# Last two layers of a four-layer transformer: projection, norm, router, experts and last norm in one block by groups of tokens

**Profiler page.** One profiled execution on the slowest core, in us unless ns is written; L12 is line 12 of the kernel. 1 busy time (PEld: TensorE's weight loads), 2 busy tenths in 40 slices (PEclk: granted clock), 3 DMA queues, 4 the chain that ended last, 5 costly groups with the idle time before them and its releaser, 6 DMA issues. The chain is left out here.

```text
span 2897.3 us, 53660 instructions
## 1 busy us (share of the span) xinstructions
PE 2555.9 (88%) x20836; PEld 1536.5 (53%) x20836; DVE 1842.1 (64%) x3378; ACT 1547.6 (53%) x2938; POOL 1198.6 (41%) x1567
## 2 busy tenths in 40 slices
PE   4777799999999999897897699986869999969998
PEld 3555477777777777575565333334322222236666
DVE  7783466777676676684684566654668888832323
ACT  3443566666666665574564366652116777744333
POOL 4571466666666666551441266650013333300000
PEclk6878799999999999999998699996979999979999
DMA  4000201001010010210110210100023000000000
GB/s 143 31 2 1 70 22 26 22 23 26 19 26 24 20 25 5 80 39 12 31 35 12 88 55 33 34 9 2 0 74 101 26 25 26 17 1 1 1 0 14
DMA packets 53674, 86.97 MB, mean 30 GB/s; under 512 B 17871, under 2 KB 23634, under 8 KB 52283
## 3 DMA queue, kind: packets, MB, share of 16 engines
q1 hardware_dynamic: 53436, 83.71, 10.0%
HBM read 46.12 MB, written 7.34 MB: 18 GB/s over the span
## 5 line engine op out<-in xcount | busy, mean ns | idle before, releaser
L1403 POOL TENSOR_TENSOR l_probs<-l_probs,l_row_inv 128x1024 f32<-128x1024 f32 x256 | 481.6, 1902 | 288.9 <-DVE l_row_inv L1514 288.9
L2624 DVE TENSOR_REDUCE l_lowest<-bank 128x1 f32<-128x1024 f32 (+7 forms) x512 | 486.7, 983 | 155.7 <-PE bank L2536 81.3
L2699 ACT ACTIVATE l_probs_T<-bank 128x512 f32<-128x512 f32 (+3 forms) x896 | 439.7, 555 | 267.5 <-PE bank L2554 264.5
L1526 DVE CUSTOM_DVE_ANT_0 l_probs<-bank,l_neg_bias 128x1024 f32<-128x1024 f32 x256 | 303.2, 1222 | 200.5 <-PE bank L1433 200.4
L1597 ACT COPY l_probsT<-bank 128x512 f32<-128x512 f32 x256 | 149.8, 585 | 297.9 <-PE bank L1450 297.9
L1587 ACT ACTIVATE l_probs<-l_probs,l_neg_max 128x1024 f32<-128x1024 f32 x256 | 292.6, 1146 | 13.1 <-DVE l_neg_max L1526 9.6
L2533 PE MATMUL bank<-l_k_rows,l_q_rows 72*128 72x512 bf16 (+2 forms) x896 | 271.4, 376 | 27.2 <-DMA l_q_rows<-l_parts_q 21.5
L2554 PE MATMUL bank<-l_q_rows,l_k_rows 120*128 120x512 bf16 (+3 forms) x896 | 261.9, 362 | 20.4 <-POOL l_q_rows L2459 17.6
L1450 PEld LDWEIGHTS bank<-ident,l_probs 128*128 128x128 f32 x2048 | 219.3, 141 | 102.3 <-POOL l_probs L1403 87.9
L1433 PE MATMUL bank<-l_k,l_q 64*128 64x512 f32 x1024 | 259.3, 625 | 10.4 <-DVEq L48 6.1
L2571 PE MATMUL bank<-l_probs_T,l_v_pair 128*32 128x512 f32 (+3 forms) x1792 | 251.0, 560 | 11.3 <-issue 4.3
(11 more groups left out here) (341 smaller groups left out, 4170.3 us busy)
## 6 DMA issues: line engine op xcount, KB each, us to landing
l_rot_across<-l_rot SPq DMA_DIRECT2D x256, 64.0 KB, 2.0
l_k_rows<-l_parts_k SPq DMA_DIRECT2D x64, 144.0 KB
l_q_rows<-l_parts_q SPq DMA_DIRECT2D x192, 48.0 KB
f1l_v_skewed<-f1l_v SPq DMA_DIRECT2D x64, 130.0 KB, 2.4
f_coef<-in_L_up_weights SPq DMA_DIRECT2D x3, 1536.0 KB, 12.1
f_coef<-in_L_down_weights SPq DMA_DIRECT2D x9, 512.0 KB, 3.8
f_w<-in_L_w SPq DMA_DIRECT2D x2, 2304.0 KB
l_parts_q<-l_parts SPq DMA_DIRECT2D x4, 768.0 KB, 4.4
```

Of the source, the lines that this page charges most:

```text
L1403: nc.gpsimd.tensor_tensor(p, p, rinv[:, u:u + 1].broadcast_to([P, L]), ALU.mult).then_inc(p_full.sem, 1)
L1526: nc.vector.tensor_tensor_reduce(probs[:, n % RING, j, :], slots[j][:, :], nbias[:, odd, j, c0:c0 + L], 1.0, HUGE, ALU.add, ALU.min, nmax[ ...
L2624: v_.tensor_reduce(low[:, j, 0, qt:qt + 1], s_slot[place["scores", p, n] % 2][:, 0:seen(qt)], AX.X, ALU.min).then_inc(s_free, 1)
L2699: nc.scalar.activation(pT[:, slot_of(t - 1, n), c0:c1], ring[bank][:, c0 - half * 512:512], ACT.Exp, scale=-1.0).then_inc(e_full, 1)
```

**Old kernel.**

| what | value |
|---|---|
| median of the runs | 2900.3 us |
| the profiled execution: its own time, its span | 2899.02 us, 2897.3 us |
| busy over the span: TensorE, VectorE, ScalarE, GpSimd | 88%, 64%, 53%, 41% |
| mean granted TensorE clock | 0.931 |
| layer 2: last instruction of the experts' block ends, next block's first transfer is issued | 2133.3 us, 2133.58 us |
| layer 3: last routed matmul's reader on VectorE starts; last store is issued | 2884.01 us; 2891.74 us |
| VectorE, one group: residual add, statistics, their aggregation, epsilon, scaling, copy back | 0.69, 0.87, 0.38, 0.17, 1.11, 0.43 us |
| GpSimd: four 128x512 float32 adds | 5.86 us |
| VectorE in the layer-2 experts, one tile: product with the gates, reduction, add to the residual | 1.23, 1.90, 0.29 us |

**Task.**

```python
def _L2_ffn_ref(x, w_in, w_out, w1, w2, wg, we, gb, eb):   # HIDDEN 256, 2 groups of 4 experts, top 2
    shared = _swiglu(flat @ w_in.T) @ w_out.T
    g_probs = jax.nn.softmax(flat @ wg.T + gb, axis=-1)
    g_idx = jnp.argmax(g_probs, axis=-1)
    e_logits = flat @ we.T + eb
    masked = jnp.where(g_idx[:, None] == egid[None, :], e_logits, -jnp.inf)
    p_expert = jax.nn.softmax(masked, axis=-1) * g_prob
    topv, topi = jax.lax.top_k(p_expert, TOP_K)
    w_se = jnp.zeros((S, NUM_EXPERTS), x.dtype).at[jnp.arange(S)[:, None], topi].add(topv)
    h = _swiglu(flat @ w1.T)                # one hidden layer for all routed experts
    for e in range(NUM_EXPERTS):
        routed = routed + h * w_se[:, e:e + 1] @ w2[e].T
    return (shared + routed).reshape(Bs, Ts, C)

def _L3_ffn_ref(x, w_router, W1, b1, W2, b2, Ws1, bs1, Ws2, bs2):   # D_FF 512, 8 experts, top 2
    probs = jax.nn.softmax(jnp.einsum('btd,ed->bte', x, w_router), axis=-1)
    vals, idx = jax.lax.top_k(probs, TOP_K)
    gates = jnp.sum(jax.nn.one_hot(idx, N_EXPERTS, dtype=x.dtype) * vals[..., None], axis=-2)
    hs = jax.nn.gelu(jnp.einsum('btd,fd->btf', x, Ws1) + bs1)
    acc = jnp.einsum('btf,df->btd', hs, Ws2) + bs2
    h = jax.nn.gelu(jnp.einsum('btd,efd->btef', x, W1) + b1)
    y = jnp.einsum('btef,edf->bted', h, W2) + b2
    return SCALE * (acc + jnp.einsum('bted,bte->btd', y, gates))
...
    x = _layernorm(x + _L2_attn_ref(...), axis=-1)
    x = _layernorm(x + _L2_ffn_ref(...), axis=-1)
    x = _layernorm(x + _L3_attn_ref(...), axis=-1)
    x = _layernorm(x + _L3_ffn_ref(...), axis=-1)
    return x
```

**Patch.** The projection, its norm, the router, the experts and the last norm of a layer become one block, and the loops over batch elements are unrolled. The projection of all groups runs first, with the residual added in place and statistics taken behind each; then groups are scaled, turned and multiplied by the up weights one after another. In layer 3 the shared expert of all four groups comes first, and the router's matmuls stand ahead of the fourth shared unit's down matmuls; the gates are computed on VectorE between the shared adds. Router weights are loaded with the expert weights during attention; router and shared biases are added by VectorE or GpSimd in place of one-row matmuls. In layer 2 the sum over experts moves from a VectorE reduction to adds on GpSimd. The last norm of a group is taken while the next group is computed, and layer 3 stores each group as it is done. In the two local layers, the last group's statistics and scaling come after `product(2)` and inside the first group's turn.

The diff, cut (removed code of the old blocks is shown by the kernel above):

```diff
@@ -2108,18 +2108,19 @@
                     stats_of(STATS_AT[n])
                 if n in SCALE_AT:
                     scale_of(SCALE_AT[n])
-            product(0)
-            product(1)
-            stats_of(NG - 1)
-            product(2)
-            scale_of(NG - 1)
+            for m in range(F1_CHUNKS):
+                product(m)
             for g in range(1, NG):
                 product(F1_CHUNKS * g)
+                if g == 1:
+                    stats_of(NG - 1)
                 if last and g >= 2:
                     norm.vector_scale(dve, c, g - 2)
                 add_down(g - 1)
                 product(F1_CHUNKS * g + 1)
                 product(F1_CHUNKS * g + 2)
+                if g == 1:
+                    scale_of(NG - 1)
                 if not last:
                     store_high(g - 1)
             if last:
@@ -2221,12 +2222,13 @@
             gelu(1)
             take_h(1)
             gelu(2)
-            rstd_of(NG - 1)
             for g in range(1, NG):
                 gelu(F1_CHUNKS * g)
                 if last and g >= 2:
                     store(g - 2)
                 gelu(F1_CHUNKS * g + 1)
+                if g == 1:
+                    rstd_of(NG - 1)
                 if last:
                     norm.scalar_root(act, g - 1)
                 if g + 1 < NG:
...
+        tail(k, o_tok, wo, weights)
...
+class Project:
+    def __init__(self, k, ctx, name, o_tok, wo):
         sem = lambda n: k.sem(name + n, ctx)
-        oT = k.sb(name + "_oT", [P, 2, 512], ctx=ctx)
-        o_turned, o_taken, own = sem("_o_turned"), sem("_o_taken"), sem("_own_dve")
-        norm = Norm(k, ctx, name, NG)
-        block = ctx.enter_context(nc.Block())
-
-        @block.tensor
-        def _(pe):
-            norm.start(pe, None, None)
-            for e in range(NG + 3):
-                if e < NG:
-                    if e >= 2:
-                        pe.wait_ge(o_taken, e - 1)
-                    for i in range(GROUP):
-                        mm = pe.transpose(k.ps_turned[e % 2][:, i * P:(i + 1) * P], o_tok[:, GROUP * e + i, :],
-                                          k.ident[:, :])
-                    mm.then_inc(o_turned, 1)
-                if 1 <= e <= NG:
-                    g = e - 1
-                    pe.wait_ge(o_taken, e)
-                    pe.wait_ge(norm.y_free.sem, norm.y_free.at(0, g - 2))
-                    for i in range(GROUP):
-                        mm = pe.matmul(k.ps_out[g % 2][:, i * C:(i + 1) * C], oT[:, g % 2, i * P:(i + 1) * P], wo[:, :],
-                                       start=True, stop=True)
-                    mm.then_inc(norm.y_full.sem, 1)
-                if e >= 3:
-                    norm.tensor(pe, 0, e - 3, (e - 3) % 2, k.ps_scores[0])
-
-        @block.scalar
-        def _(act):
-            norm.start(None, None, act)
-            for e in range(NG + 3):
-                if e < NG:
-                    act.wait_ge(o_turned, e + 1)
-                    if e >= 2:
-                        act.wait_ge(norm.y_full.sem, norm.y_full.at(0, e - 2))
-                    nc.scalar.copy(oT[:, e % 2, :], k.ps_turned[e % 2][:, :]).then_inc(o_taken, 1)
-                if 1 <= e <= NG:
-                    norm.scalar_root(act, 0, e - 1, (e - 1) % 2)
-                if e >= 3:
-                    norm.scalar_store(act, 0, e - 3, k.ps_scores[0], xcol(e - 3))
-            act.wait_ge(norm.xT_ready.sem, norm.xT_ready.at(0, NG - 1))
-
-        @block.vector
-        def _(dve):
-            norm.start(None, dve, None)
-            chain = Count(dve, own)
-            norm.vector_pipelined(dve, chain, 0, [((e, e % 2, GROUP * e, k.ps_out[e % 2][:, :]), {})
-                                                  for e in range(NG)])
-
-
-def l2(k):
-
-    with ExitStack() as ctx:
-        w = F2Weights(k, ctx)
-        small_head_attention(k, "l2", "L2_qkv", True, "L2_denom_bias", "L2_wo", "L2_attn_bo", w.load)
-        l2_ffn(k, w)
-
-
-def l3(k):
-
-    with ExitStack() as ctx:
-        w = F3Weights(k, ctx)
-        small_head_attention(k, "l3", "L3_qkv", False, None, "L3_wo", "L3_attn_bo", w.load)
-        l3_ffn(k, w)
-
-
+        self.k, self.o_tok, self.wo = k, o_tok, wo
+        self.oT = k.sb(name + "_oT", [P, 2, 512], ctx=ctx)
+        self.turned, self.taken, self.y_full, self.y_added = (sem(n) for n in ("_turned", "_taken", "_y_full", "_y_added"))
+    def tensor_turn(self, pe, g):
+        need(pe, self.taken, g - 1)
+        for i in range(GROUP):
+            mm = pe.transpose(self.k.ps_turned[g % 2][:, i * P:(i + 1) * P], self.o_tok[:, GROUP * g + i, :],
+                              self.k.ident[:, :])
+        mm.then_inc(self.turned, 1)
+    def tensor_y(self, pe, g):
+        pe.wait_ge(self.taken, g + 1)
+        need(pe, self.y_added, g - 1)
+        for i in range(GROUP):
+            mm = pe.matmul(self.k.ps_out[g % 2][:, i * C:(i + 1) * C], self.oT[:, g % 2, i * P:(i + 1) * P],
+                           self.wo[:, :], start=True, stop=True)
+        mm.then_inc(self.y_full, 1)
+    def tensor(self, pe):
+        for g in range(NG + 1):
+            if g < NG:
+                self.tensor_turn(pe, g)
+            if g >= 1:
+                self.tensor_y(pe, g - 1)
+        pe.wait_ge(self.taken, NG)
+    def scalar_take(self, act, g):
+        act.wait_ge(self.turned, g + 1)
+        need(act, self.y_full, g - 1)
+        self.k.nc.scalar.copy(self.oT[:, g % 2, :], self.k.ps_turned[g % 2][:, :]).then_inc(self.taken, 1)
+    def vector_add(self, dve, g):
+        x = self.k.x_tok[:, g * 512:(g + 1) * 512]
+        dve.wait_ge(self.y_full, g + 1)
+        self.k.nc.vector.tensor_tensor(x, x, self.k.ps_out[g % 2][:, :], ALU.add).then_inc(self.y_added, 1)
+        dve.wait_ge(self.y_added, g + 1)
...
+class Router:
...
+        self.bank = k.ps_turned[0][:, 0:TILES * n_in].rearrange("p (t e) -> p t e", e=n_in)
+    def load(self, sp, w_dram, b_dram):
+        d = self.k.dram
+        sp.dma_start(self.w[:, :], d[w_dram]).then_inc(self.loaded, 16)
+        sp.dma_start(self.rank[:, :, :], d["rank"]).then_inc(self.loaded, 16)
+        if b_dram:
+            sp.dma_start(self.bias[:, :], d[b_dram][0, :].partition_broadcast(P)).then_inc(self.loaded, 16)
...
+    def tensor(self, pe):
+        self.wait_loaded(pe)
+        for t in range(TILES):
+            c0 = xcol(t // GROUP) + (t % GROUP) * P
+            mm = pe.matmul(self.bank[:, t, :], self.k.xT[:, c0:c0 + P], self.w[:, :], start=True, stop=True)
+        mm.then_inc(self.logits, 1)
+    def scalar(self, act):
+        a_ = self.k.nc.scalar
+        if self.groups:
+            act.wait_ge(self.passes, 1)
+            a_.activation(self.gp[:, :, :], self.gp[:, :, :], ACT.Exp).then_inc(self.acts, 1)
+        act.wait_ge(self.passes, 2 if self.groups else 1)
+        a_.activation(self.probs[:, :, :], self.probs[:, :, :], ACT.Exp).then_inc(self.acts, 1)
+    def vector_logits(self, dve, own):
+        v = self.k.nc.vector
+        self.wait_loaded(dve)
+        dve.wait_ge(self.logits, 1)
+        if self.has_bias:
+            ins = v.tensor_tensor(self.lg[:, :, :], self.bank, self.bias[:, :].unsqueeze(1).broadcast_to([P, TILES, self.n_in]),
+                                  ALU.add)
+        else:
+            ins = v.tensor_copy(self.lg[:, :, :], self.bank)
+        ins.then_inc(self.taken, 1)
+        dve.wait_ge(self.taken, 1)
...
+        half, quarter, part = sb("_half", [P, 512]), sb("_quarter", [P, 256]), sb("_part", [P, C])
+        router = w.router
+        project = Project(k, ctx, "f2o", o_tok, wo)
+        first, second = TokenNorm(k, ctx, "f2a"), TokenNorm(k, ctx, "f2b")
+        u_full, silu_ready, hid_ready = sem("_u_full"), sem("_silu_ready"), sem("_hid_ready")
+        z_full, z_added = sem("_z_full"), sem("_z_added")
+        r_full, r_free, summed = sem("_r_full"), sem("_r_free"), sem("_summed")
+        own_s, own_pool = sem("_own_dve"), sem("_own_pool")
         block = ctx.enter_context(nc.Block())
+        group = lambda g: k.x_tok[:, g * 512:(g + 1) * 512]
+        tile = lambda t: k.x_tok[:, t * C:(t + 1) * C]
+        slot = lambda n: k.ps_scores[n % 2]
         @block.tensor
         def _(pe):
+            project.tensor(pe)
             pe.wait_ge(w.loaded, 48)
+            def up(g):
+                pe.wait_ge(first.xT_ready, g + 1)
+                for c in range(NP):
+                    n = g * NP + c
+                    need(pe, hid_ready, n - 1)
+                    for i in range(2):
+                        mm = pe.matmul(slot(n)[:, i * 512:(i + 1) * 512], w.up[:, c, i, :], k.xT[:, xcol(g):xcol(g) + 512],
+                                       start=True, stop=True)
+                    mm.then_inc(u_full, 1)
+            def shared(g):
+                pe.wait_ge(hid_ready, g * NP + CH)
+                pe.wait_ge(project.y_added, NG)
+                need(pe, z_added, g - 1)
+                for c in range(CH):
```

(281 more changed lines are left out.)

277 lines of the change are left out of this document (20 added, 257 removed).

**Outcome.** Change in run time: -3.8%.

The changed kernel takes 2790.35 us (median, 2789.14 to 2791.09), the kernel before 2900.34 us on the same chip: a ratio of 0.9618, 95% interval 0.9602 to 0.9635, or 110 us less. The profiled execution's span is 2787.4 us against 2897.3 us.

A forecast was written before the change was run, and what follows sets the result against it. TensorE was taken to bound the last two layers' expert stages, which run one behind another. Layer 2's 50 us, layer 3's about 37 and 2 per local layer summed to 91 us less: 2809 us, 8 in 10 between 2789 and 2828.

The forecast's parts named there:

- 15 us for both: Layers 2 and 3, projection start to first hidden matmul: about 15 us instead of 53.6 and 39.3, removing 38 and 24.
- forecast 50 us: Layer 2: 15 + 33 up + 4 router + 8 shared + 56 routed + 10 tail, plus 4 of stalls, against 180.
- VectorE's 1.9 us reduction per tile: Layer 2's routed tiles: the reduction goes to GpSimd, TensorE then bounds the layer, at an estimated 3.5 us a tile warm.
- The danger named as the way to the other side: GpSimd's adds may take 6 us per tile and unrolled programs may stall on instruction loading; kernel ends at 2915 us.
- forecast 37 us: Layer 3 in all: 24 + 12 - 4 + 4, given as about 37 us less.
- 24 for the front: Layer 3, projection start to first hidden matmul: 39.3 us becomes about 15, removing 24 us.
- 12 for the batch border and bias matmuls: Layer 3's border between batch elements, with loop and bias matmuls gone: 11 to 14 us less, entered as 12.
- less 4 for the router: Layer 3's warm router matmuls: about 4 us, subtracted from the gain.
- 4 for the end: Layer 3's tail and the smaller last store: 4 us less.
- forecast 4 us: The two local layers together: 2 us less in each, from statistics moved.
- the term of 2 us for each layer: Each local layer: 2 us less, estimated from the 1.5 us of statistics moved.
- The forecast of 11 to 14 us for the border between the batch elements and the bias matmuls: Layer 3: TensorE ends at 2741.1, resumes at 2747.8, then runs slower matmuls; without loop and bias matmuls, 11 to 14 us less.

**Why the prediction was right, and where its sum was short.**

The forecast was 2809 us, 91 us less than before, with 8 chances in 10 between 2789 and 2828 us; measured were 2790.35 us, 110 us less. The direction and the main mechanism were right. Two terms of the sum were too small, for two different reasons, and together they took the time to within 1.4 us of the lower end of the range. The forecast had no term for either cause, so that its range still held is in part luck.

**The main cause is the serial front of the last two layers, and it was sized rightly.** Before, TensorE's first hidden product came 53.6 us (layer 2) and 39.3 us (layer 3) after the projection started, because the norm of all groups, the router's load, its matmuls and the ranking each ended before the next began. After, it comes 15.4 and 15.6 us behind, so the two fronts lost 61.9 us. The forecast was 15 us for both. When the changed kernel was made to finish all norms and the ranking before its first hidden product, 39.2 of these 61.9 us came back, and the kernel took 2818.1 us, 27.7 us more. So about 28 of the 110 us are pure overlap of ranking and norms with expert matmuls, after what the router's matmuls cost in the stream of products. The other 22.7 us of the fronts come from what stood there and is gone: a transfer of router weights that TensorE waited 3.4 to 4.6 us for, one-row bias matmuls of 9.5 us in layer 2 where VectorE now adds the bias, norms that scaled each group before the next was added, and block boundaries. How those divide was read from the trace and not tried one by one.

**Layer 2: forecast 50 us, measured 51.3.** It was to take 130 us and took 128.8. The claim that VectorE's 1.9 us reduction per tile would leave the path and TensorE bound the routed tiles held: put back on VectorE, it made the kernel take 2800.3 us, 9.9 us more, with 64.7 us from the first tile's product to the last in place of 54.5. The danger named as the way to the other side, GpSimd at 6 us per tile, did not come: its four adds of a tile take 3.2 us while TensorE gives a tile every 3.45 us. Nor did a program without loops cost time: with layer 3's loop alone written out, the kernel before took 2898.55 us, against 2898.51.

**Layer 3: forecast 37 us, measured 46.4. The missing 10 us were one wait that the diff drops and the prediction has no term for.** (Its terms, 24 for the front, 12 for the batch border and bias matmuls, less 4 for the router, and 4 for the end, add up to 36, not 37.) The front gave 23.7 us and the end 4.9, but the expert stretch between them gave 17.8 where 12 less 4 had been counted. In the kernel before, TensorE waited ahead of each unit's up products until its own down product of two units earlier had signalled; a unit is one expert on one group. By the order of the queue, that product is the one right in front. So the wait can only be met once that product's last matmul is done and its signal has come back, and TensorE stood still once per unit. The two steps of a unit took 7.36 us with the wait and 7.00 us with only this wait taken away, and the kernel before then took 2889.9 us against 2900.1 (ratio 0.9966, interval 0.9954 to 0.9977). Put into the changed kernel, the wait cost 11.5 us (2801.8 us). Both directions agree, and so do the stretches of the traces, 10.0 us shorter and 10.4 us longer. The page of the Trainium skill called TensorE: Matmul & The Clock Gate says, in the section Step-by-step: what each phase is for, that the drain of one matmul normally overlaps the fill of the next, which is why a stream runs faster than its single latencies. The 0.35 us per wait measured here agree with that in direction; how much of them is the drain and how much the way of the signal, no run separates. The wait protected nothing on TensorE: the hidden buffer is written by ScalarE, which had its own wait for the same signal and still has it.

The prediction took the steady units to run as before, although 5% of their time was a wait. The sign of it is the step of the loop, 7.36 us for passes that need 7.00. The view of what ended TensorE's idle times is a poor one: in the kernel before it lists only 16 idle times of 4.0 us together as released by the down product on the same engine, for 34 such waits, and in the kernel with layer 3's loop written out, which has the same wait and a step of 7.40 us, it lists none.

**Local layers: forecast 4 us, measured 7.2 with that part alone (4.3 to 10.1), and 12.2 between the traces of before and after.** The step that failed is the term of 2 us for each layer, taken from the 1.5 us of statistics that were moved. What mattered was what the moved instructions wait for: the statistics sat 9.8 us on a transfer of the last group's tokens, and VectorE works in order, so the third product and behind it TensorE's down product (8.93 us idle) waited for a transfer that they do not need. With the reorder, the down product starts 9 us earlier after the up products in front of it. The statistics still wait, but TensorE has the down product and the next group's first products to do meanwhile, and then idles 2.3 and 1.2 us. Over eight traces, any with the new order ends the local layers at least 9.9 us earlier than any with the old one; why the medians of the part alone give 7.2 us is open.

The forecast missed by 19 us. Layer 3's term was short by 9.4 us, layer 2's by 1.3, and that of the local layers by 3 (by the experiment's median) to 8 (between the traces).

**The batch border.** The forecast of 11 to 14 us for the border between the batch elements and the bias matmuls was not tried by itself. With the 10.0 to 10.4 us that the wait is worth in this stretch taken off the 17.8, 7.4 to 7.8 us are left, close to the 8 that the sum had. One premise was wrong: the forecast put the border down to the loop, and with the loop written out and the order kept TensorE still idles 5.1 us there (5.3 before). In the changed kernel no norm stands between two groups' products, and the trace shows no such gap. And one cost was missing, which the gain hides: the router's 32 matmuls, which stand in the up stream now, took 4.0 us as forecast, but TensorE's granted clock was at its lower level behind them, and the 32 down passes that follow took 6.4 us until the next up product in place of 3.6. In layer 2 the 16 up passes behind them took 8.65 us in place of 6.86.

**What to carry to other kernels.**

Ask of each row in a saturated stretch whether it is work or work plus a wait: compare the step of a steady loop with the passes in it, and look in the program for waits in which an engine waits for its own last instruction. A wait for a buffer belongs to the engine that writes the buffer. When an instruction is moved in an in-order queue, price what it waits for and who stands behind it, not its own duration; and when stages run one behind another, first take the part that needs only the first group and start it there.

**What the runs showed of the hardware.**

**TensorE's clock fell behind narrow matmuls, in the middle of a busy stretch.** These are short windows of the changed kernel around the router's matmuls, which stream 8 columns each and run from 2533.5 to 2537.5 us. A row gives the window, its length, the busy time (and instructions) of TensorE's matmuls, its weight loads, VectorE, ScalarE and GpSimd, then the granted clock, and last the DMA share and GB/s:

```profile
2530.00:2533.50 3.50, 3.50 (x12) 1.59 (x10) 0.57 (x1) 2.62 (x4) 1.26 (x1) 1.00 0.00 0
2533.50:2537.50 4.00, 4.00 (x34) 4.00 (x32) 0.00 (x0) 0.71 (x2) 0.00 (x0) 0.87 0.00 0
2537.50:2540.50 3.00, 3.00 (x15) 3.00 (x16) 0.00 (x0) 0.00 (x0) 0.00 (x0) 0.50 0.00 0
2540.50:2544.00 3.50, 3.50 (x21) 3.50 (x21) 0.00 (x0) 0.00 (x0) 0.00 (x0) 0.60 0.02 5
2544.00:2548.00 4.00, 4.00 (x16) 2.09 (x14) 0.69 (x1) 2.53 (x4) 0.00 (x0) 1.00 0.00 0
```

TensorE is shown as busy throughout, and yet the granted clock goes from 1.00 (2.4 GHz) to 0.50 (1.2 GHz) as these matmuls end, and is back at 1.00 from 2544 us on. In layer 2 it falls at the same place, to 0.51 between 1983.5 and 1987 us. The 32 router matmuls of layer 3 take 7.0 us in the kernel before, where the granted clock is 0.50 throughout. The loss behind them is about 2.8 us in layer 3 and 1.8 us in layer 2. No run changed the width of these matmuls, so what about them the clock answered to is not shown.

**VectorE ran slower beside GpSimd's adds.** VectorE's rows in layer 2 of the changed kernel, epsilon and four scalings, while GpSimd sums the experts:

```profile
2023.91 0.88 DVE L434 TENSOR_SCALAR f2b_rstd<-f2b_mean_var 128x4 f32<-128x4 f32 x1
...
2026.24 3.15 DVE L447 TENSOR_SCALAR x_tok<-x_tok,f2b_mean_var,f2b_rstd 128x128 f32<-128x128 f32 x4
```

Four scalings take 3.15 us here and 1.11 us in the kernel with the sum back on VectorE, where GpSimd is idle; the epsilon step takes 0.88 us and not 0.17. The Trainium skill's page SBUF — State Buffer, section Who interferes with whom, says that such a VectorE operation can need the port pair that it shares with GpSimd, and that one then blocks the other for a whole instruction. The longer VectorE steps agree; GpSimd was not held up measurably, since its sixteen 128x512 adds take 1.260 to 1.267 us each, whatever VectorE does beside them. The cost here is at most a few microseconds: VectorE waited 21.4 us for TensorE in that stage anyway, but TensorE waited 1.2 us for the end of a scaling three times.
